# Soft experts of an early-fusion block: four batches side by side on the partitions, in two groups

**Profiler page.** The page is one execution under the profiler, slowest core; times in us unless marked ns, Lnnn a source line. Parts: engine busy times, 40 slices in busy tenths (PEclk is TensorE's granted clock), DMA queues, the critical chain, the costliest instruction groups (busy, mean ns, idle before and its releaser), DMA issues. The chain is left out here.

```text
span 2716.4 us, 74938 instructions
## 1 busy us (share of the span) xinstructions
PE 2542.6 (94%) x29336; PEld 1722.5 (63%) x29336; DVE 2483.3 (91%) x3770; ACT 1392.7 (51%) x2302; POOL 1350.4 (50%) x1019
## 2 busy tenths in 40 slices
PE   4999999788879999999999999999999999999577
PEld 2777777555546666666666666666666666666335
DVE  6999999888889999999999999999999999999583
ACT  5676766555545545545444545545444544554231
POOL 0000000555556666666666666666666766666210
PEclk8999999899989999999999999999999999999765
DMA  7321210211100000000000000000000000000001
GB/s 153 96 51 36 51 35 18 62 36 41 35 7 14 10 8 12 6 12 6 12 6 12 6 12 12 6 12 6 12 6 12 6 12 12 6 12 7 6 0 58
DMA packets 45139, 62.39 MB, mean 23 GB/s; under 512 B 4416, under 2 KB 36160, under 8 KB 44760
## 3 DMA queue, kind: packets, MB, share of 16 engines
q1 hardware_dynamic: 43928, 61.07, 8.5%
q10 hardware_dynamic: 1152, 0.51, 0.1%
HBM read 41.66 MB, written 3.93 MB: 17 GB/s over the span
## 5 line engine op out<-in xcount | busy, mean ns | idle before, releaser
L1231 POOL TENSOR_TENSOR phi_lo<-phi,phi_hi 128x1024 bf16<-128x1024 f32 x240 | 511.2, 2130 | 459.8 <-DVE phi_hi L1112 459.8
L1022 ACT ACTIVATE o_hi<-ps_u 128x512 bf16<-128x512 f32 x240 | 143.3, 597 | 705.1 <-PE ps_u L927 705.1
L941 PE MATMUL ps_y<-staging,o_hi 128*128 128x384 bf16 x1920 | 470.4, 327 | 9.6 <-DVE o_lo L1134 1.9
L941 PE MATMUL ps_y<-staging,o_lo 128*128 128x384 bf16 x1920 | 469.0, 326 | 0.0
L941 PE MATMUL ps_y<-wf_lo,o_hi 128*128 128x384 bf16 x1920 | 468.9, 326 | 0.0
L1224 POOL TENSOR_TENSOR q_ssq<-q_ssq,half 128x8 f32<-128x8 f32 x240 | 405.9, 1691 | 18.8
L1013 ACT ACTIVATE phi<-ps_t,betat,gt 128x512 f32<-128x512 f32 (+1 forms) x640 | 384.8, 672 | 0.8 <-PE ps_t L896 0.8
L1090 DVE SCALAR_TENSOR_TENSOR shared<-q_sum,shared 128x512 f32<-128x512 f32 x240 | 374.3, 1559 | 1.4
L154 PE MATMUL acc<-w_b,feat 128*128 128x384 bf16 x1728 | 295.5, 331 | 42.8 <-DVE w_b L266 39.4
L154 PEld LDWEIGHTS acc<-w_b,feat 128*128 128x128 bf16 x1728 | 168.5, 99 | 158.3 <-DVE w_b L266 40.0
L941 PEld LDWEIGHTS ps_y<-staging,o_lo 128*128 128x128 bf16 x1920 | 187.8, 98 | 124.2
(11 more groups left out here) (218 smaller groups left out, 5664.4 us busy)
## 6 DMA issues: line engine op xcount, KB each, us to landing
kv_now<-kvs SPq DMA_DIRECT2D x40, 390.0 KB, 2.6
xt<-in_x_dram SPq DMA_DIRECT2D x32, 320.0 KB, 5.5
wf_f<-in_wf_dram SPq DMA_DIRECT2D x24, 384.0 KB, 3.2
xt<-in_x_dram SPq DMA_DIRECT2D x32, 256.0 KB, 6.0
out_dram<-h SPq DMA_DIRECT2D x8, 480.0 KB, 2.9
staging<-in_wq_t_dram SPq DMA_DIRECT2D x1, 3072.0 KB, 11.0
staging<-in_tok_w_dram SPq DMA_DIRECT2D x12, 192.0 KB, 8.8
staging<-in_kv_w_dram SPq DMA_DIRECT2D x1, 1536.0 KB, 15.3
```

What stands on the lines that cost most here:

```text
L941: last = nc.tensor.matmul(ps_y[:, n, 0:HC], lhs, w[part][:, c, n * HC:(n + 1) * HC], start=c == 0 and lhs is oh and part == 'wf_hi', stop= ...
L1022: nc.scalar.activation(o_hi[:, j % 2], ps_u[:, 0:OC], ACT.Copy).then_inc(s["o_hi_done"], 1)
L1231: nc.gpsimd.tensor_tensor(phi_lo[:, j % 2], phi[:, j % 2], phi_hi[:, j % 2], ALU.subtract).then_inc(s["phi_lo_done"], 1)
```

**Old kernel.**

| what | value |
|---|---|
| time, median of 3 runs | 2717.93 us (2717.76 to 2718.2) |
| time of the profiled execution | 2718.29 us |
| its span | 2716.4 us |
| last addition of the attention stage (DVE, L1170) begins at | 2541.12 us |
| first transpose of the experts stage (PE, L1598) begins at | 2550.31 us |
| busy from 2540 to 2717 us, sum of the stretches: PE, DVE, ACT, POOL | 122.2, 113.5, 43.5, 22.6 us |
| granted TensorE clock from 2550 to 2670 us, by stretches of 10 us | 0.50 to 0.84 |
| granted TensorE clock from 2670 us to the end | 0.50 |

**Computes.**

```python
Xn = l2_normalize(layernorm(h), axis=-1)
sp = l2_normalize(slot_params, axis=1) * scale          # 192 x 32
logits = jnp.einsum('bmd,dnp->bmnp', Xn, sp)
D = softmax(logits, axis=1)                              # over the 640 tokens
C = softmax(logits.reshape(b, m, n * p), axis=2)         # over the 32 slots
X_tilde = jnp.einsum('bmd,bmnp->bnpd', Xn, D)
H = gelu(jnp.einsum('bnpd,ndh->bnph', X_tilde, W_down) + b_down)
Y_tilde = jnp.einsum('bnph,nhd->bnpd', H, W_up) + b_up
h = h + jnp.einsum('bnpd,bmnp->bmd', Y_tilde, C)
```

**Modification.**

`soft_experts` is written anew. Four batches form a group, and their 32 slots each fill the 128 partitions: logits, softmax over the tokens, gathered rows and mixing weights of a group are tiles of 128 rows, and most instructions run once for a group where they ran once for a batch. The rows are normalised on ScalarE by one instruction for each tile of tokens. Two tiles of 192 columns are transposed together as three blocks of 128, and stay in f32; the logits are f32 matmuls, each writing 32 output partitions, with the partition range changing from one matmul to the next. The experts run once for each group. The first group's experts and mixing stand between steps of the second group.

```diff
+    GROUPS = 2
+    GB = BATCH // GROUPS
+    GT = GB * TPB
+    NG = GB * NP_
+    GPAIRS = GT // 2
+    ROUNDS = ((0, 2), (2, 2), (4, 1))
...
-        xh = sb("xh4", [P, 2, NTOK], BF16)
-        xl = sb("xl4", [P, NTOK], BF16)
...
-        sl_hi = sb("slots_hi", [P, 2, NP_], BF16)
-        sl_lo = sb("slots_lo", [P, 2, NP_], BF16)
...
+        xn = sb("xn4", [P, TILES, DIM])
+        xt = sb("xt4", [P, TILES // 2, 3 * P])
...
+            def _(sp):
+                sp.wait_ge(s["sl_zero"], 1)
+                for rows, k, source in ((slice(0, P), 0, a['slots'][:, 0]), (slice(0, TAIL), 1, a['slots'][0:TAIL, 1]),
+                                        (slice(0, TAIL), 2, a['slots'][TAIL:P, 0]),
+                                        (slice(TAIL, P), 2, a['slots'][0:TAIL, 1]),
+                                        (slice(TAIL, P), 3, a['slots'][0:TAIL, 0])):
+                    sp.dma_start(sl[rows, k, :], source).then_inc(params_in, 16)
...
+                for g in range(GROUPS):
+                    for c in range(GB):
+                        b = GB * g + c
+                        sp.wait_ge(s["added"], len(ROUNDS) * GB * g + (len(ROUNDS) - 1) * GB + c + 1)
+                        sp.dma_start(out[b].rearrange("(t p) d -> p t d", p=P),
+                                     h[:, TPB * b:TPB * (b + 1), :]).then_inc(s["out_done"], 16)
...
-                        for t in range(TPB):
-                            nc.vector.tensor_scalar(xn[:, u, t, 0:DIM], h[:, TPB * b + t, :], st[:, u, t, 0:1],
-                                                    fac[:, u, t:t + 1], ALU.subtract, ALU.mult)
-                            last = nc.vector.tensor_scalar(xn[:, u, t, DIM:2 * P], h[:, TPB * b + t, P:DIM],
-                                                           st[:, u, t, 0:1], fac[:, u, t:t + 1], ALU.subtract, ALU.mult)
...
-                            nc.vector.tensor_tensor(xl[:, at], ps_x[:, k, 0:P], xh[:, 0, at], ALU.subtract)
-                            nc.vector.tensor_tensor(xh[TAIL:P, 1, at], ps_x[TAIL:P, k, P:2 * P], xh[TAIL:P, 1, at],
-                                                    ALU.subtract).then_inc(s["xl_ready"], 1)
...
+                def move_x(pair):
+                    dve.wait_ge(s["turned"], pair + 1)
+                    nc.vector.tensor_copy(xt[:, pair, :], ps_x[:, 1, 0:3 * P]).then_inc(s["xt_odd"], 1)
...
+                def add(g, r, c):
+                    t0, nt = ROUNDS[r]
+                    n = TPB * (GB * g + c) + t0
+                    dve.wait_ge(s["mixed"], len(ROUNDS) * g + r + 1)
+                    rows = h[:, n:n + nt, :]
+                    nc.vector.tensor_tensor(rows, mix_bank(c)[:, 0:nt * DIM].rearrange("p (t d) -> p t d", t=nt), rows,
+                                            ALU.add).then_inc(s["added"], 1)
...
+                nc.vector.memset(sl[:, :, :], 0.0).then_inc(s["sl_zero"], 1)
+                stats(0)
+                slots_square()
+                stats(1)
+                factors(0)
+                slots_scale()
+                stats(2)
+                factors(1)
+                move_x(1)
...
+                def normalize(b):
+                    act.wait_ge(s["shifted"], b + 1)
+                    for n in range(TPB * b, TPB * (b + 1)):
+                        nc.scalar.activation(xn[:, n, :], h[:, n, :], ACT.Identity, bias=shift[:, n:n + 1],
+                                             scale=fac[:, n:n + 1]).then_inc(s["xnorm"], 1)
...
-                        for k in range(2):
-                            o = ps_l[0:NP_, k, 0:HT]
-                            at = slice(k * HT, (k + 1) * HT)
-                            nc.tensor.matmul(o, sl_hi[:, 0, :], xh[:, 0, at], start=True, stop=False)
-                            nc.tensor.matmul(o, sl_lo[:, 0, :], xh[:, 0, at], start=False, stop=False)
-                            nc.tensor.matmul(o, sl_hi[:, 0, :], xl[:, at], start=False, stop=False)
-                            nc.tensor.matmul(o, sl_hi[:, 1, :], xh[:, 1, at], start=False, stop=False)
-                            last = nc.tensor.matmul(o, sl_lo[0:TAIL, 1, :], xh[0:TAIL, 1, at], start=False, stop=True)
-                        last.then_inc(s["lt"], 1)
...
+                def turn_x(pair):
+                    pe.wait_ge(s["xnorm"], 2 * pair + 2)
+                    if pair >= 2:
+                        pe.wait_ge(s["xt_odd" if pair % 2 else "xt_even"], pair // 2)
+                    both = xn[:, 2 * pair:2 * pair + 2, :].rearrange("p t d -> p (t d)")
+                    for k in range(3):
+                        last = nc.tensor.transpose(ps_x[:, pair % 2, k * P:(k + 1) * P], both[:, k * P:(k + 1) * P],
+                                                   ident[:, :])
+                    last.then_inc(s["turned"], 1)
...
+                def logits_of(g):
+                    pe.wait_ge(s["sl_ready"], 4)
+                    pe.wait_ge(s["xt_even"], GPAIRS // 2 * (g + 1))
+                    pe.wait_ge(s["xt_odd"], GPAIRS // 2 * (g + 1))
+                    if g:
+                        pe.wait_ge(s["ct_lo_ready"], g)
+                    for t in range(TPB):
+                        for part in range(2):
+                            for c in range(GB):
+                                pair, odd = divmod(TPB * (GB * g + c) + t, 2)
+                                k = 1 if part else 2 * odd
+                                last = nc.tensor.matmul(ps_l[c * NP_:(c + 1) * NP_, t * P:(t + 1) * P],
+                                                        sl[:, 2 * odd + part, :], xt[:, pair, k * P:(k + 1) * P],
+                                                        start=part == 0, stop=part == 1)
+                    last.then_inc(s["lt"], 1)
...
+                def gather(g):
+                    pe.wait_ge(s["dt_ready"], g + 1)
+                    for t in range(TPB):
+                        for c in range(GB):
+                            last = nc.tensor.matmul(ps_c[c * NP_:(c + 1) * NP_, XR:XR + DIM],
+                                                    dt_[:, g, t, c * NP_:(c + 1) * NP_], xn[:, TPB * (GB * g + c) + t, :],
+                                                    start=t == 0, stop=t == TPB - 1)
+                    last.then_inc(s["xtilde"], 1)
...
+                        o = ps_s[0:HID, 0, 256 + n * J:256 + (n + 1) * J]
+                        nc.tensor.matmul(o, wd[:, 0, n, :], xd[:, g, 0, n], start=True, stop=False)
+                        last = nc.tensor.matmul(o, wd[0:TAIL, 1, n, :], xd[0:TAIL, g, 1, n], start=False, stop=True)
+                    last.then_inc(s["down"], 1)
...
+                def go_up(g):
+                    pe.wait_ge(s["hid"], g + 1)
+                    J = GB * SLOTP
+                    for n in range(EXPERTS):
+                        for k, (lo, rows) in enumerate(((0, P), (P, TAIL))):
+                            last = nc.tensor.matmul(ps_s[0:rows, 1, k * NG + n * J:k * NG + (n + 1) * J],
+                                                    wu[:, n, lo:lo + rows], ht[:, g, n], start=True, stop=True)
+                    last.then_inc(s["up"], 1)
...
+                def mix(g):
+                    pe.wait_ge(s["yr_lo_ready"], g + 1)
+                    pe.wait_ge(s["ct_lo_ready"], g + 1)
+                    for r, (t0, nt) in enumerate(ROUNDS):
+                        if r or g:
+                            pe.wait_ge(s["added"], GB * (len(ROUNDS) * g + r))
+                        for t in range(nt):
+                            at = slice((t0 + t) * P, (t0 + t + 1) * P)
+                            for n, (lhs, rhs) in enumerate(((ct_hi, yr_hi), (ct_hi, yr_lo), (ct_lo, yr_hi))):
+                                for c in range(GB):
+                                    rows = slice(c * NP_, (c + 1) * NP_)
+                                    bank = ps_x[:, c] if c < 2 else ps_s[:, c - 2]
+                                    last = nc.tensor.matmul(bank[:, t * DIM:(t + 1) * DIM], lhs[rows, g, at], rhs[rows, g, :],
+                                                            start=n == 0, stop=n == 2)
+                        last.then_inc(s["mixed"], 1)
...
+                for pair in range(GPAIRS):
+                    turn_x(pair)
+                logits_of(0)
+                turn_x(10)
+                turn_logits(0)
+                turn_x(11)
+                turn_x(12)
+                turn_dispatch(0)
+                turn_x(13)
+                gather(0)
+                turn_x(14)
+                turn_combine(0)
+                turn_x(15)
+                turn_x(16)
+                turn_rows(0)
+                turn_x(17)
+                turn_x(18)
+                go_down(0)
+                turn_x(19)
+                logits_of(1)
+                turn_logits(1)
+                go_up(0)
+                turn_dispatch(1)
+                turn_back(0)
+                gather(1)
+                mix(0)
+                turn_combine(1)
```

(299 more changed lines are left out.)

431 lines of the change are left out of this document (54 added, 377 removed).

**Forecast.** The prediction took TensorE to set the experts stage's pace once VectorE was relieved. From 2541 us its terms of 10, 15, 30, 42, 22, 12 and 7 us made about 138, hence 2681 us, between 2658 and 2704.

**After the run.** Faster: a run takes 2.3% less time than it did.

The kernel after the change took 2655.07 us (median of four runs, 2652.76 to 2656.54), the kernel before 2717.85 us (2717.49 to 2718.2). The ratio is 0.9768, with a 95% interval from 0.9751 to 0.9785: 62.8 us less, where 37 were forecast. The time lies 3 us under the lower end of the range.

The account below looks back on a forecast made before the run.

Parts of the forecast that it names:

- the overlap on TensorE: Logits, gathering and mixing: matmuls on four partition ranges taking turns overlap, making about 12, 9 and 6 us of the three.
- VectorE's relief: Experts stage: without normalising and split, VectorE needs about half of its 113 us, and TensorE sets the pace.
- the first transpose: Start of the experts stage, from 2541 us to the first transpose: 10 us.
- the sum: Experts stage: seven terms added from 2541 us, about 138 us where 175 stood.
- The steps from the second logits to the end of the first mixing: Middle of the experts stage: second logits, going up, gathering and the first mixing, 42 us.
- an allowance: Within the 42 us: 21 us beyond the priced matmuls, for additions, softmax steps and handovers.
- The second group's experts: After the first mixing: the second group's experts, 22 us, with going down about as much as going up's 7.3 us.
- The first group's pass: The first group's logits and softmaxes, while the second group is normalised: 30 us.
- the last mixing: Mixing of the second group, waiting for its additions after each round: 12 us.
- Ten pairs: After the first transpose: ten pairs of token tiles, 15 us.
- the stores: End of the kernel: four stores that begin together, 7 us in the sum.
- The way to the other side: Logits, gathering and mixing: matmuls don't overlap, some 50 us more, 2728 us; slower was given 0.05.

**Why the prediction was right in its direction and fell short in size.**

**The main cause.** The softmax and gathering of a group is a chain of small steps that pass from engine to engine, and it takes about as long for four batches side by side as for one. From the first logits matmul to the end of the gathering, with the next rows' transposes in between, a pass took 14.0 to 15.2 us for one batch in the kernel before, 15.7 us for two batches in a run with four groups, and 14.3 us for four in the changed kernel. The gathering alone took 3.41 us for one batch, 3.42 us for two, 3.43 us for four. Two passes in place of eight brought that part of the stage from 122.0 to 62.7 us, with most of the first group's experts inside the 62.7, and the whole kernel from 2717.85 to 2655.07 us. With four groups of two batches it took 2705.01 us: 49.9 of the 62.8 us were back, though the experts, which also ran twice more, have 18.5 us of them in the chain of waits. No run changed the number of softmax passes with the experts' passes held.

**What lets a pass stay short** is the overlap on TensorE. The prediction expected matmuls that write different ranges of output partitions to overlap, having seen it only for ranges of rows. That was right: with all matmuls of one range issued before the next, logits and gathering took 34.9 us instead of 14.7 and the kernel 2671.98 us, 16.9 more, although part of the overlap was still there. The Trainium skill, "TensorEngine Tiling (Array Packing)", Theoretical Speedup, gives up to four times where a dimension is at most 32. The trace agrees: the gathering took 3.43 us for the work that took four times 3.41 us before, both at 1.2 GHz.

**VectorE's relief** was named first, as what stops TensorE's waiting, so that TensorE would set the pace. Of the 15.8 us that TensorE waited for normalised rows, 9.6 were the one wait ahead of the first transpose, which the sum has again as its first term. VectorE's busy time did fall to less than half (113.5 to 47.7 us), but that alone isn't the gain. In the kernel before, leaving out the split took off 12.3 us for 23.4 us of work, and moving the rows to ScalarE as well lost 10.9 us of them again (2715.23 us). In the changed kernel, normalising on VectorE took 3.2 us more (2658.26 us). Nor does TensorE set the pace: it is busy for 62.7 of the stage's 113.1 us. What the chain shows are handovers from engine to engine; that they, more than VectorE's load, made TensorE wait in the kernel before is argued from these runs and not shown alone.

**The step that failed is the sum, which was 25 us too high, and one term made half of it.** The steps from the second logits to the end of the first mixing were put at 42 us and took 28.7 (21.7 and 7.0). The prediction's own prices for them, 6 for the logits, 7.3 for going up, 4.5 for gathering and 3 for the mixing's matmuls, make 21; the other 21 were an allowance for additions, softmax steps and handovers that no row carried. The priced matmuls took 17.2 us (4.15, 6.62, 3.43 and 3.0), and what the allowance stood for 11.5 us. In the chain the additions hold the mixing up for 1.96 us in each of two rounds, the softmax steps take 0.7 to 1.3 us each, and the handovers 0.02 to 0.3 us. The second group's experts were put at 22 us and took 15.4: going down was priced "about as much" as going up, 7.3 us, and measured 3.1; the kernel before had shown 0.23 us for two of its 32 records, 3.7 us. The first group's pass was 26.35 us for 30, the last mixing 8.3 for 12. Ten pairs (14.65 us for 15) and the stores (7.2 for 7) were right. The first transpose came later than thought, 12.5 us for 10: VectorE waited 5.7 us for the parameters, whose ten loads one queue issues one after the other.

**The way to the other side**, 2728 us without any overlap, did not come, and its price was not put to the test. With the ranges one after another in program order the kernel is still 44.7 us faster than before, but matmuls of neighbouring ranges still overlapped in part, and TensorE was granted a clock of 0.72 and 0.79 in the two logits.

**What to carry to other kernels.**

Where a stage is a chain of short steps over several engines, count the passes through the chain before the load of any engine: independent problems laid side by side on the partitions take the steps together, and a pass of four took here what a pass of one had taken (14.3 us against 14.0 to 15.2). Keep out of the repeated pass whatever doesn't shrink with the group, such as the experts' matmuls (at 1.2 GHz going up took 6.7, 6.9 and 7.3 us with 8, 16 and 32 columns for an expert), or it is paid once for each. In a sum, give handovers the length that the chain of waits shows, not an allowance.

**What the runs showed of the hardware.**

- Matmuls on a range of rows didn't wait for earlier ones on another range: in the run with the loops turned round, the third batch's first matmul began at 2660.49 us, while the last of the first two batches, ahead of it in program order, began at 2660.96 us. The 24 matmuls of a round were over 2.04 us after the first began (2659.88 to 2661.92), though in series they would need an estimated 24 times 0.16 us, 3.8 us. With the ranges in turn a round took 1.15 us at the same clock.
- Output ranges did the same in that run, as far as the starts tell: in logits and gathering the last four records of a range began in pairs with the first four of the next. With 20 records to a range the logits kept most of them single, so that 80 took 10.5 and 9.7 us instead of 3.7 and 4.2. The order of the loop, with the ranges in turn, gives the rest of the overlap.
- The granted clock in these stretches was 0.72 and 0.79 in the two logits in series, 0.64 and 0.56 where they overlapped. In the first logits in series TensorE worked for 5.8 us at 1.2 GHz before the clock rose to 2.4 GHz; in the changed kernel's second going up it was busy for 6.9 us at 1.2 GHz, and the clock did not rise. The matmuls that stood in series thus cost less than they would have at 1.2 GHz throughout.
- ScalarE took 0.46 us for each normalised tile of 192 columns (18.3 us for 40), VectorE 0.31 us (12.3 us for 40).
